# First update batch's operands ahead of the last token store, and a semaphore of its own for a group's values

**Profiler page.** One profiled execution on the slowest core, in us unless ns is written; L12 is line 12 of the kernel. 1 busy time (PEld: TensorE's weight loads), 2 busy tenths in 40 slices (PEclk: granted clock), 3 DMA queues, 4 the chain that ended last, 5 costly groups with the idle time before them and its releaser, 6 DMA issues. The chain is left out here.

```text
span 4566.7 us, 172950 instructions
## 1 busy us (share of the span) xinstructions
PE 4266.9 (93%) x78949; PEld 2396.8 (52%) x78950; DVE 1968.6 (43%) x4098; ACT 3229.5 (71%) x3613; POOL 490.8 (11%) x827
## 2 busy tenths in 40 slices
PE   5999999999989999997999999999999998888887
PEld 2555555555554444443555566666666664444442
DVE  4555443555446556653444543222222223333333
ACT  3787777777883333324888899999999996556650
POOL 1111111000000000000111111000000001111111
PEclk7999999999999999998999999999999999999997
DMA  5443333222223132323333343333333334344432
GB/s 131 120 120 105 104 90 111 79 70 70 77 68 56 50 76 62 73 63 68 98 103 111 116 117 107 97 100 95 97 98 96 96 98 95 91 91 98 99 86 50
DMA packets 183249, 414.97 MB, mean 91 GB/s; under 512 B 37664, under 2 KB 39730, under 8 KB 181932
## 3 DMA queue, kind: packets, MB, share of 16 engines
q1 hardware_dynamic: 132748, 255.94, 20.4%
q0 software_dynamic: 49760, 147.89, 13.2%
HBM read 283.11 MB, written 95.40 MB: 83 GB/s over the span
## 5 line engine op out<-in xcount | busy, mean ns | idle before, releaser
L1022 ACT ACTIVATE ring<-scores 128x1024 f32<-128x1024 f32 x3072 | 2892.2, 1032 | 721.0 <-PE scores L869 715.6
L869 PE MATMUL scores<-ops 96*32 96x256 bf16 (+1 forms) x49152 | 1931.7, 277 | 128.3 <-ACT ring L1022 66.2
L884 PE MATMUL acc<-ring,vop 128*32 128x256 f32 x24576 | 1900.7, 382 | 40.5 <-issue 40.2
L869 PEld LDWEIGHTS scores<-ops 96*32 96x32 bf16 (+1 forms) x49152 | 1088.4, 96 | 1259.6 <-ACT ring L1022 955.9
L884 PEld LDWEIGHTS acc<-ring,vop 128*32 128x32 f32 x24576 | 725.8, 112 | 54.5 <-issue 39.9
L1420 DVE STREAM_TRANSPOSE tq<-acc 128x512 f32<-128x512 f32 x192 | 137.3, 715 | 981.4 <-PE acc L884 901.1
L1046 ACT ACTIVATE ring<-scores,spare 128x512 f32<-128x512 f32 x256 | 175.0, 687 | 493.3 <-PE scores L678 493.1
L678 PE MATMUL scores<-att,weights 128*128 128x512 f32 x1024 | 462.3, 594 | 6.8 <-DVE ring L1503 5.9
L678 PEld LDWEIGHTS scores<-att,weights 128*128 128x128 f32 x1024 | 192.4, 190 | 249.2 <-issue 239.5
L1503 DVE SCALAR_TENSOR_TENSOR ring<-scores,spare,ring 128x512 f32<-128x512 f32 x256 | 190.1, 750 | 282.9 <-ACT ring L1046 282.6
L580 POOL DMA_DIRECT2D att<-anorm x320 | 159.8, 505 | 1260.6 <-DVE anorm L1429 1257.2
(11 more groups left out here) (275 smaller groups left out, 2527.6 us busy)
## 6 DMA issues: line engine op xcount, KB each, us to landing
ops<-qp_scratch SPq DMA_DIRECT2D x672, 128.0 KB
ops<-kp_scratch SPq DMA_DIRECT2D x480, 128.0 KB
qp_scratch<-q_parts POOLq DMA_DIRECT2D x96, 384.0 KB, 4.0
ops<-gate_scratch SPq DMA_DIRECT2D x128, 256.0 KB
weights<-weight_scratch POOLq DMA_DIRECT2D x120, 256.0 KB, 8.9
val_scratch<-vst POOLq DMA_DIRECT2D x96, 256.0 KB, 4.4
vop<-val_scratch SPq DMA_DIRECT2D x48, 512.0 KB
vop<-ktok_scratch SPq DMA_DIRECT2D x48, 512.0 KB
```

Of the source, the lines that this page charges most:

```text
L869: ins = pe.matmul(into[c:c + 32, j * QW:(j + 1) * QW], k_op[g][0:K, j, kt * 128 + c:kt * 128 + c + 32], q_op[g][0:K, j, qq * QW:(qq + 1) * ...
L884: ins = pe.matmul(acc[hf][32 * j:32 * j + 2 * D, lo:lo + QW], v_op[g][:, kt, j, :], ring[:, w % RINGS, j * QW:(j + 1) * QW], start=(kt == ...
L1022: act.activation(vtile[:] if item is None else ring[:, w % RINGS, :], scores[n % 2][:], ACT.Exp, scale=ROUND_SCALE[r]).then_inc(probs_read ...
```

**Old kernel.**

| what | value |
|---|---|
| median of three runs | 4563.9 us |
| the profiled execution, its own time | 4568.42 us |
| its span | 4566.7 us |
| TensorE matmuls busy | 4266.9 us (93%) |
| ScalarE busy | 3229.5 us (71%) |
| VectorE busy | 1968.6 us (43%) |
| mean granted TensorE clock | 0.975 |
| TensorE waiting for SyncE's loads of `vop`, before the scores | 30.2 us (values from `val_scratch`, 14 times) and 19.2 us (from `ktok_scratch`, 2 times) |
| TensorE's scores waiting for the exponentials | 66.2 us in 73 waits |

**Computes.**

```python
x = _L0_conv_ref(x, ...)            # group norm, 8-head attention over 1024 tokens, projection, residual
x = _L1_conv_ref(x, ...)            # adds a sine pattern
t = _to_tokens(x)
t = t + _L2_attn_ref(_ln_t(t), ...) # 8 heads; scores of tokens in other hash buckets are set to 0
t = t + _L2_ffn_ref(_ln_t(t), ...)  # 8 experts, top 2 weigh the sum, every expert is computed
t = t + _L3_attn_ref(_ln_t(t), ...) # below
t = t + _L3_ffn_ref(_ln_t(t), ...)

# inside _L3_attn_ref: three updates of q, then the attention proper
for _ in range(UPDATE_STEPS_MAX):
    attn = jax.nn.softmax(jnp.einsum('bhqd,bhkd->bhqk', q, k) / scale, axis=-1)
    new_q = jnp.einsum('bhqk,bhkd->bhqd', attn, k)
    diff = jnp.linalg.norm(new_q - q)
    q = jnp.where(diff > UPDATE_EPS, new_q, q)
attn = jax.nn.softmax(jnp.einsum('bhqd,bhkd->bhqk', q, k) / scale, axis=-1)
out = jnp.einsum('bhqk,bhkd->bhqd', attn, v)
```

**Patch.** In the sync program the two `load_group` calls for batch 0 of round 2 are moved in front of the last `keep_tokens`. The DMA of a group's values counts on a new semaphore `values_in[g]`; TensorE waits for `loaded[g]` (now without the values) before the group's first scores, and for `values_in[g]` before the group's first weighing.

```diff
+        values_in = [sem(f"values_in{g}") for g in range(GROUPS)]
...
-        GROUP_LOADS = {"plain": 13, "hash": 15, "update": 13}
+        GROUP_LOADS = {"plain": 12, "hash": 14, "update": 12}
...
-                sp.dma_start(v_op[g].rearrange("p k h e -> p (k h e)"), src[...]).then_inc(loaded[g], 16)
+                sp.dma_start(v_op[g].rearrange("p k h e -> p (k h e)"), src[...]).then_inc(values_in[g], 16)
...
-            keep_tokens(B - 1)
             for g in range(GROUPS):
                 load_group(2, 0, g)
+            keep_tokens(B - 1)
...
                 pe.wait_ge(probs_ready, n + 1)
+                if (qq, kt) == (0, 0):
+                    pe.wait_ge(values_in[g], 16 * (r * B + b + 1))
```

More of the change, by code:

```diff
@@ L521, in load_group @@
                 paced()
-                sp.dma_start(v_op[g].rearrange("p k h e -> p (k h e)"), src[(b * GROUPS + g) * 128:(b * GROUPS + g + 1) * 128, :]).then_inc(loaded[g], 16)
+                sp.dma_start(v_op[g].rearrange("p k h e -> p (k h e)"), src[(b * GROUPS + g) * 128:(b * GROUPS + g + 1) * 128, :]).then_inc(values_in[g], 16)
             def bring_back(b):
```

**Predicted.** TensorE, 93% busy, was taken to bound the kernel; 18 (seam) + 2.5 (clock) + 9 (hash round) + 2 (first group) = 31.5 us, from 4563.9 to 4532.4. Predicted 4533 us, range 4519 to 4547.

**After the run.** Run time went down by 0.79%.

| | before | after |
|---|---|---|
| median of five runs | 4565.79 us (4551.13 to 4569.87) | 4528.07 us (4518.85 to 4535.84) |
| ratio, 95% interval | | 0.9921 [0.9902, 0.994] |
| span of the profiled execution | 4566.7 us | 4517.1 us |
| mean granted TensorE clock | 0.975 | 0.984 |

The kernel became 37.7 us faster by the medians, and by the ratio 36 us, with an interval of 27 to 45. Fifteen later executions of the kernel before had a median of 4560.51 us; against that one the change is worth 32.4 us. The two mean clocks are of one execution each: in those fifteen the kernel before had 0.975 to 0.983, and the one after had 0.979 to 0.983 in its other four.

What follows compares the result with a forecast made beforehand.

Steps and rivals of the forecast that it cites:

- The seam: Before round 2's first scores: half 0's loads land during chunk 15, so scores start near 2103.3 instead of 2121.34, 18 us less.
- The loads and the store moved behind are hidden: At the seam: half 1's loads and the store come later, but the second group needs them only 32 items on.
- The clock behind the seam: After the restart, some 6 us ran at half speed; with a gap of 1 us the clock should stay up, 2.5 us more.
- The hash round: Waits of 8.6 us in 12, all shorter than the slack, nearly all go, with 1.6 us of the second early wait: 9 us.
- The step that nearly all of the waits would vanish: Hash round: the first weighing stands two items, about 2 us, behind the scores; the longest of the waits is 1.7 us.
- the fear that they would turn into waits for the exponentials: Hash round: part of the forecast 9 us may turn into waits for the exponentials instead of being won.
- The very first group: At the kernel's first group 20.0 us are idle; values are the last of 13 loads, so an estimated 2 us are won.
- The way to end slower: Added waits and new order double TensorE's 40.2 us idle without releaser; half 1's loads hit the batch's stores: 4580 us; slower 0.02.

**Why the prediction was right, and where it was short.**

The main cause of the measured outcome is the early issue of half 0's loads at the seam between the expert layer and round 2. SyncE issued them behind the wait for the last chunk's tokens; now it waits only for chunk 14 and has issued them 36 us ahead of that result. TensorE's idle time in front of round 2 fell from 18.96 to 0.83 us. With this new order alone the kernel took 4538.3 us against 4560.5 (ratio 0.9957 [0.9941, 0.9973]); with the store moved behind the loads but the loads still held for the last tokens, 17.41 us of idling stayed. So it is the early issue, and not the 512 KB store that stood in front of the loads. The second cause is smaller: the waits for values in the hash round, 8.6 us, are gone.

- **The seam, forecast at 18 us: right.** The first scores stood 18.2 us behind the last token result and now stand 0.1 us behind it.
- **The loads and the store moved behind are hidden: right.** The store is issued at 2093.37 us, when round 2 is already under way, and no wait of the trace names it or half 1's loads. The expert layer takes 713.8 us in place of 713.7.
- **The clock behind the seam, forecast at 2.5 us since a gap of 1 us should leave the clock up: right in size here, but not assured, and short by a term.** From the first scores to the matmuls on `q3c` the kernel took 15.90 us and takes 11.32. Of this, 2.62 us are the clock, which had dropped to 0.50 while TensorE idled and stands at 1.00 across the seam now. That fits the Trainium skill, page "TensorE: Matmul & The Clock Gate", section "Part 1: The HAM clock gate", by which an idle engine is given the slower of two clocks: the trace agrees, 0.50 in the gap before and 1.00 across the seam after. Yet with the new order alone, and the same gap of 0.83 us, the clock fell to 0.50 for 3.4 us at this place, and the stretch took 12.97 us. A short gap doesn't assure a full clock.
- **The term that was left out** is a break of 1.78 us in the middle of a group of score matmuls, in the same stretch, which no event ended. The four kernels whose loads still wait for the last tokens have it (1.78 us in the kernel before, 3.82 with the values' own semaphore alone, 1.61 with the store put behind the loads, 2.33 with the values of the hash groups issued earlier); with the order alone it is 0.24 us, and in the full change there is none. The traces hold a clue. In each of the four, one 16 KB packet of a DMA queue that the profile calls "instruction" ends 1.3 to 1.6 us before TensorE resumes, and with the order alone 1.5 us before; breaks elsewhere show the same, for instance those that end at 81.29 us before (1.40 us) and at 82.07 us after (1.55 us). In the full change the packet of this stretch ended at 2097.39 us, 2.1 us before the next score tile was due. This points at TensorE waiting for its own instructions, which come later behind the data of the loads; no run tests it. The DMA view of the kernel before, from 2134 to 2136.6 us, has the packet:

```profile
q8 instruction: 1, 0.02, 2.6%
```

- **The hash round, forecast at about 9 us: mis-sized on the low side.** The time from the first to the last exponential into `vtile`, of which each of the round's 16 groups has one, fell from 637.9 to 626.9 us, 11.0 us, and the wait ahead of the first one, 21.6 - 20.0 = 1.6 us in the waits of before, went as well: 12.6 us where the waits of the kernel before were 8.6 + 1.6 = 10.2 us. Some 1.6 us of the excess is clock: at 1134.5 to 1138.5 us, just behind one of these waits, the kernel before had a granted clock of 0.57, and the exponentials there came 1.65 us later than in the kernel after. The other 0.8 us stays open. The round also varies by itself: with the waits left in it took 637.9 and 638.4 us in two kernels, both with that drop of the clock, and 634.5 us in a third without it and with 7.1 us of waits. Against these three the 626.9 us are 7.6 to 11.5 us less. The step that nearly all of the waits would vanish was right, and the fear that they would turn into waits for the exponentials was not: those stayed at 24.9 us.
- **The very first group, forecast at 2 us: mis-sized on the high side.** The wait fell from 20.0 to 18.9 us and the first exponential starts at 67.0 in place of 67.7 us. By the second group 0.1 us of that is left: the break ahead of it grew from 3.75 to 6.04 us. In the other four kernels that break was 2.9 to 4.8 us, so its growth is not put down to the change. At the end of the first round the kernel after is 1.2 us ahead, but the one with only the pace changed, whose first round is as before, is 1.1 us ahead too; that gain is not shown to be the change's. The 2 us took the values for one load among thirteen that share the engines. The rates say otherwise: in the half-microsecond slices of the DMA view below the thirteen loads move at 98 to 152 GB/s for as long as keys and queries are among them, and the end of the values at 336 and 377. At the seam, too, waiting for twelve loads and not thirteen, with the order as before, saved only 1.60 us.
- **The sum, 31.5 us, against 37.7 by the medians and 32.4 against the fifteen later executions.** What the trace locates in the changed places is 36.7 us, 5.2 more than the sum: 2.1 behind the seam, 3.6 in the hash round and 0.2 at the seam, less 0.7 up to the hash round. That the medians come near the sum is in part luck, as their own spread is of that size.
- **The way to end slower** that the prediction named, idle time without a releaser doubling, didn't come: before the weighings it went from 40.2 to 32.0 us, and before the scores from 9.7 to 15.0.

The DMA view of the kernel after, from 2050 to 2070 us, in 40 slices (the engines' busy tenths, then what they moved):

```profile
DMA  9999999999999899999999789000000000000000
GB/s 135 131 111 107 111 152 111 111 98 143 119 115 115 111 152 98 115 107 152 119 131 107 139 336 377 0 8 0 0 0 0 0 0 0 0 0 0 0 0 0
```

The two parts are separate gains: 0.9957 for the order and 0.998 for the semaphore multiply to 0.9937, within the interval of the whole, 0.9921 [0.9902, 0.994]; against the fifteen executions that the parts are compared with, the ratio of the medians is 0.9929 for the whole. The semaphore isn't the only cure for the hash round: with the shared semaphore kept and the last loads of a hash group merely issued at 24 weighed items in place of 28, the round took 626.5 us.

The profiled spans differ by 49.6 us, 12 more than the medians. That part lies in the last round. The table by stretch from that round's first exponential to the end, for the kernels before and after, and then for the one with the values issued earlier:

```profile
3675.60:4566.70 891.10, 777.21 (x12905) 406.52 (x12897) 308.56 (x865) 511.59 (x561) 116.90 (x221) 0.91 0.38 88
```

```profile
3638.60:4517.10 878.50, 770.32 (x12905) 403.15 (x12897) 308.43 (x865) 511.99 (x561) 116.91 (x221) 0.92 0.39 90
```

```profile
3662.90:4548.50 885.60, 775.66 (x12905) 407.80 (x12897) 308.48 (x865) 511.11 (x561) 116.42 (x221) 0.92 0.39 89
```

The last kernel changes nothing in that round, and its round is 5.5 us shorter than before too; the kernel with the order alone, which changes nothing there either, shows 877.4 us. So the last round's length varies by some 14 us from one execution to the next at a clock of 0.91 to 0.93, and its 12.6 us are not put down to the change.

**What to carry to other kernels.**

A queue that issues in program order makes every transfer behind a wait as late as that wait, whatever the transfer itself needs. At a seam between two layers, ask of each load which result frees its buffer, and put the load at that place; here that was worth 18 us and 3 to 5 us more behind the seam, and the store that stood in front only 1.6.

Where one semaphore covers operands with different first uses, look at when the last one is issued before splitting it: in the hash round an earlier issue gave the same as a semaphore of its own, 626.5 and 626.8 us in place of 637.9.

Read a gain from matching instructions of the two traces, not from the two spans: here the spans overstate it by 12 us. And look at the same stretch in a kernel that leaves it alone: the hash round, untouched, varied by 4 us.

**What the runs showed of the hardware.**

The loads of one queue came in the order of their issue, and the last of them, though the largest, arrived quickly. With thirteen loads issued within 6 us of each other behind the last token store, dropping the last from the condition moved the restart by only 1.60 us of 18.96. That fits the Trainium skill, page "DMA: Bandwidth & Descriptors", section "Queues, rings and completion order", by which each DMA engine takes a ring's descriptors in their order.

A 128 KB load of keys or queries fills 16 partitions in rows of 2 KB, and a 512 KB load of values fills 128 in rows of 4 KB. With the first kind the queue moved 98 to 152 GB/s from 2050 us on, with the DMA engines 90% or more busy in nearly all slices, and the last two slices, where only the second is left, show 336 and 377. The trace has the first rows of the values starting before 2060 us, and up to 2061.5 us they too went at the slow rate, 107 to 139 GB/s, so the form of the load alone isn't shown to set it. The time of a group's operands is thus mostly that of its keys and queries, although a quarter of the bytes is values.

Short drops of the clock can follow waits of a microsecond or two, and don't always. These are tables by stretch of the kernel before, first behind a wait of 1.34 us for values, then behind one of 1.67 us:

```profile
1134.50:1138.50 4.00, 4.00 (x68) 2.45 (x62) 1.06 (x2) 2.23 (x3) 0.00 (x0) 0.57 0.04 9
1333.80:1337.80 4.00, 3.98 (x78) 2.33 (x82) 1.48 (x3) 1.94 (x2) 0.00 (x0) 1.00 0.07 26
```

The first had a clock of 0.57, the second, behind the longer wait, 1.00. With the order alone the clock fell at the same group of the hash round as in the first, at a wait of 1.21 us:

```profile
1134.50:1138.50 4.00, 3.77 (x56) 2.39 (x60) 0.00 (x0) 2.05 (x2) 0.50 (x1) 0.57 0.02 4
```
